# Attention maxima: pairs of query tiles in two two-bank slots, and the products issued before the fourth score block

### Which function is being tuned?

```python
# S = 4096 tokens, D = 256, H = 16 heads of 16
xn = _layernorm(x)
qkv = xn @ c_attn_w + c_attn_b
scores = jnp.einsum('bhqd,bhkd->bhqk', q, k) / jnp.sqrt(jnp.float32(hd))
scores = jnp.where(causal[None, None], scores, mask_value)
attn = jax.nn.softmax(scores, axis=-1)
...
attn = jnp.where(div_heads[None, :, None, None], scaled, attn)
out = jnp.einsum('bhqk,bhkd->bhqd', attn, v)
...
x = x + attention(xn) + experts(xn)
```

### What was edited?

Query tiles are taken two at a time: the ring psM becomes two slots of two banks, and m_ready and m_done count pairs. VectorE reduces a pair with one instruction over 2 x 512 columns when both halves have the full width, and with two instructions on the diagonal. TensorE issues the halves of a pair apart, spread over the four steps of a quad; it waits for the slot before the first half and signals after the second. In quads with four whole score blocks the previous quad's products are issued after the third score block (n == 2) in place of after the fourth; in the others they stay last. ScalarE takes o_keep ahead of a quad's first exponential in place of behind its second, and o_copy ahead of the quad's last exponential in place of behind it. The weights by which `spread()` deals out the tiles change too.

```diff
@@ -44,19 +44,20 @@
 
 
 HALF = NT // 2
-TILES_LATE = [(i, c) for c in range(NCH - 1, -1, -1) for i in range(max(4 * c, HALF), NT)]
-TILES_EARLY = [(i, c) for c in range(NCH // 2 - 1, -1, -1) for i in range(4 * c, HALF)]
+TILES_LATE = [(i, c) for c in range(NCH - 1, -1, -1) for i in range(max(4 * c, HALF), NT, 2)]
+TILES_EARLY = [(i, c) for c in range(NCH // 2 - 1, -1, -1) for i in range(4 * c, HALF, 2)]
 NTL = len(TILES_LATE) + len(TILES_EARLY)
 LATE_OVER = NQ - 6
 START = 1
 CREDIT = 2
 RING = 3
-MAX_RING = 4
-
-
-def tile_width(tile):
+MAX_RING = 2
+
+
+def tile_widths(tile):
+
     i, c = tile
-    return min(CH, (i + 1) * P - c * CH)
+    return [min(CH, (row + 1) * P - c * CH) for row in (i, i + 1)]
 
 
 def ends_tile(u):
@@ -67,17 +68,17 @@
 def spread():
 
 
-    COST, NORMALIZE, FINISH = 64, 700, 1200
+    COST, NORMALIZE, FINISH = 96, 0, 1200
     for ahead in range(len(TILES_EARLY)):
         stream = TILES_EARLY[ahead:] + TILES_LATE + TILES_EARLY[:ahead]
         early_end, late_end = len(TILES_EARLY) - ahead, NTL - ahead
-        total = sum(tile_width(t) + COST for t in stream) + NCH * NORMALIZE + 2 * FINISH
+        total = sum(sum(tile_widths(t)) + COST for t in stream) + NCH * NORMALIZE + 2 * FINISH
         beside, t, spent = [], 0, 0
         for u in range(NQ):
             spent += NORMALIZE if ends_tile(u - 3) else 0
             first = t
             while t < NTL and (spent < total * (u + 1) / NQ or u == NQ - 1):
-                spent += tile_width(stream[t]) + COST
+                spent += sum(tile_widths(stream[t])) + COST
                 t += 1
                 if t in (early_end, late_end):
                     spent += FINISH
@@ -873,7 +874,7 @@
                 nm2 = sb("nm2", [P, PARTS + 1, NT], F16, scope=scope)
                 mT = sb("mT", [(PARTS + 1) * NT, P], F16, scope=scope)
                 psS = scope.enter_context(nc.psum_tensor("psS", [P, RING, CH], F32))
-                psM = scope.enter_context(nc.psum_tensor("psM", [P, MAX_RING, CH], F32))
+                psM = scope.enter_context(nc.psum_tensor("psM", [P, MAX_RING, 2, CH], F32))
                 psO = scope.enter_context(nc.psum_tensor("psO", [P, CH], F32))
                 aug_ones, pads = sem("aug_ones"), sem("pads")
                 loaded, late_half_loaded = sems("loaded"), sem("late_half_loaded")
@@ -898,8 +899,8 @@
                 assert 3 <= TURN_EARLY < TURN_LATE < NQ - 1 and QUADS[TURN_EARLY + 2][0] > NCH // 2
                 block = scope.enter_context(nc.Block())
 
-                FIRST_TURN = len(TILES_LATE) + M_LINKS + 1
-                assert FIRST_TURN + 2 < len(FIRST_TILES)
+                FIRST_TURN = len(TILES_LATE) + M_LINKS
+                assert FIRST_TURN < len(FIRST_TILES)
 
 
                 FIRST_UNITS, HEAD_UNITS = len(FIRST_TILES) + 1, NTL + 2
@@ -920,7 +921,7 @@
 
                 def negm_at(slot):
 
-                    return psM[:, slot, :].bitcast(F16)[0:(PARTS + 1) * NT, 0:P]
+                    return psM[:, slot, 0, :].bitcast(F16)[0:(PARTS + 1) * NT, 0:P]
 
                 def heads(eng, step):
 
@@ -964,6 +965,8 @@
                 widths = [[sum(w for n, _, w in places(u) if n == m) for m in range(places(u)[3][0] + 1)] for u in range(NQ)]
                 first_unit = [sum(len(w) for w in widths[:u]) for u in range(NQ + 1)]
                 NU = first_unit[NQ]
+
+                PRODUCTS_AT = [2 if len(w) == 4 else 3 for w in widths]
 
                 def before(n):
 
@@ -1076,7 +1079,13 @@
                         i, c = tile
 
                         dve.wait_ge(m_ready, START + n + 1)
-                        dve.tensor_reduce(mxp[:, i, c:c + 1], psM[:, slot, 0:tile_width(tile)], AX, ALU.max).then_inc(m_done, 1)
+                        first, second = tile_widths(tile)
+                        if first == second:
+                            ins = dve.tensor_reduce(mxp[:, i:i + 2, c], psM[:, slot], AX, ALU.max)
+                        else:
+                            dve.tensor_reduce(mxp[:, i, c:c + 1], psM[:, slot, 0, 0:first], AX, ALU.max)
+                            ins = dve.tensor_reduce(mxp[:, i + 1, c:c + 1], psM[:, slot, 1, 0:second], AX, ALU.max)
+                        ins.then_inc(m_done, 1)
 
                     def finish(n, late, tiles, part):
 
@@ -1166,12 +1175,12 @@
                     def step(h, j, g, i):
                         for u in range(NQ):
                             last, before_last = back(h, j, u, 1), back(h, j, u, 2)
+                            if before_last and ends_tile(before_last[2]):
+                                o_keep(before_last[0], before_last[2])
                             for m in range(len(widths[u])):
+                                if m == len(widths[u]) - 1 and last and ends_tile(last[2]):
+                                    o_copy(last[0], last[2])
                                 exp(h, u, m)
-                                if m == 1 and before_last and ends_tile(before_last[2]):
-                                    o_keep(before_last[0], before_last[2])
-                            if last and ends_tile(last[2]):
-                                o_copy(last[0], last[2])
 
                     passes(act, step)
                     o_keep(H - 1, NQ - 2)
@@ -1199,20 +1208,23 @@
                                             tile_position=(r, 0))
                         return ins
 
-                    def tile(n, slot, jg, tile):
+                    def tile(n, slot, jg, tile, part):
 
                         i, c = tile
-                        w = tile_width(tile)
+                        i, w = i + part, tile_widths(tile)[part]
                         diagonal = c == i // 4
 
-                        pe.wait_ge(m_done, START + n + 1)
+                        if part == 0:
+
+                            pe.wait_ge(m_done, START + n + 1)
                         r = take_group()
                         rows = slice(r, r + PAIRS * HD)
-                        ins = pe.matmul(psM[:, slot, 0:w], qa[jg][rows, i * P:(i + 1) * P], ka[jg][rows, c * CH:c * CH + w],
+                        ins = pe.matmul(psM[:, slot, part, 0:w], qa[jg][rows, i * P:(i + 1) * P], ka[jg][rows, c * CH:c * CH + w],
                                         start=True, stop=not diagonal, tile_position=(r, 0))
                         if diagonal:
-                            ins = add_mask(psM[:, slot, w - P:w], maskS, r, slice(0, P))
-                        ins.then_inc(m_ready, 1)
+                            ins = add_mask(psM[:, slot, part, w - P:w], maskS, r, slice(0, P))
+                        if part == 1:
+                            ins.then_inc(m_ready, 1)
 
                     def scores(h, j, u, g):
 
@@ -1275,7 +1287,8 @@
 
                             pe.wait_ge(loaded[0], START + FIRST_LOAD)
                         n = t + (t > FIRST_TURN)
-                        tile(n, n % MAX_RING, 0, at_tile)
+                        for part in range(2):
+                            tile(n, n % MAX_RING, 0, at_tile, part)
                         if t == FIRST_TURN:
                             turn_negm(0, t + 1, (t + 1) % MAX_RING)
 
@@ -1286,12 +1299,13 @@
                             last, before_last = back(h, j, u, 1), back(h, j, u, 2)
                             for n in range(4):
 
-                                for t, of_next in tiles[n * len(tiles) // 4:(n + 1) * len(tiles) // 4]:
-                                    if t == LATE_AT:
+                                for at in range(2 * n * len(tiles) // 4, 2 * (n + 1) * len(tiles) // 4):
+                                    (t, of_next), part = tiles[at // 2], at % 2
+                                    if t == LATE_AT and part == 0:
 
                                         pe.wait_ge(loaded[1 - j], START + FIRST_LOAD + LOAD * i)
                                     unit = t + turns_before(u)
-                                    tile(before_head + unit, max_slot(j, unit), 1 - j if of_next else j, STREAM[t])
+                                    tile(before_head + unit, max_slot(j, unit), 1 - j if of_next else j, STREAM[t], part)
                                 if u == 0 and n == 0:
 
                                     pe.wait_ge(negm_loaded, START + NEGM_LOAD * (2 * h + 1))
@@ -1302,8 +1316,8 @@
                                 scores(h, j, u, n)
                                 if n == 1 and before_last and ends_tile(before_last[2]):
                                     turn(before_last[0], before_last[2])
-                            if last:
-                                products(*last)
+                                if n == PRODUCTS_AT[u] and last:
+                                    products(*last)
                             unit = done_in(u + 1, g) - 1 if u + 1 < NQ else None
                             if u == TURN_EARLY:
                                 turn_negm(2 * h + 1, before_head + unit, max_slot(j, unit))
```

### What does the profiler show before the change?

How to read it: one execution, slowest core, us unless ns; L and a number is a source line. 1 busy time by engine, 2 the same in 40 slices (tenths; PEclk the granted TensorE clock), 3 DMA queues, 4 the chain that set the end, 5 groups by cost and what they waited for, 6 DMA issues and landing times. The chain is left out here.

```text
span 2473.3 us, 56285 instructions
## 1 busy us (share of the span) xinstructions
PE 2211.4 (89%) x16851; PEld 1181.7 (48%) x16852; DVE 1576.4 (64%) x2931; ACT 1377.3 (56%) x2707; POOL 486.6 (20%) x644
## 2 busy tenths in 40 slices
PE   6565999999985999999999999999999999999987
PEld 5225999999971233333334333333343333333335
DVE  6522222222215998897897987888889789789604
ACT  1231211111110377787786777777777777777872
POOL 1362322222224002102012020120220211204000
PEclk9787999999995699999998999999999999999988
DMA  8593111111102001101101011010110100001002
GB/s 314 108 123 65 34 38 36 36 36 36 38 26 64 1 14 34 30 19 29 30 19 35 14 34 28 19 29 22 27 34 15 34 27 21 29 22 33 2 1 68
DMA packets 74412, 100.47 MB, mean 41 GB/s; under 512 B 16266, under 2 KB 54936, under 8 KB 73976
## 3 DMA queue, kind: packets, MB, share of 16 engines
q1 hardware_dynamic: 59880, 71.29, 11.1%
q0 software_dynamic: 10064, 21.94, 3.2%
q10 hardware_dynamic: 4224, 4.19, 0.5%
HBM read 70.70 MB, written 26.15 MB: 39 GB/s over the span
## 5 line engine op out<-in xcount | busy, mean ns | idle before, releaser
L1079 DVE TENSOR_REDUCE mxp<-psM 128x1 f32<-128x512 f32 (+2 forms) x2304 | 1324.3, 639 | 251.8 <-PE psM L1211 131.2
L1150 ACT ACTIVATE probs<-psS 128x512 f32<-128x512 f32 (+1 forms) x2192 | 1132.2, 594 | 412.8 <-PE psS L1231 309.1
L1231 PE MATMUL psS<-qa,ka 50*128 50x512 f16 (+3 forms) x2304 | 694.9, 373 | 53.0 <-ACT probs L1150 49.7
L1211 PE MATMUL psM<-ka,qa 48*128 48x512 f16 (+2 forms) x2304 | 668.9, 379 | 64.9 <-DMA ka<-qk_scratch 35.3
L1253 PE MATMUL psO<-probs,vh 128*32 128x512 f32 (+2 forms) x5056 | 592.3, 549 | 2.3 <-ACT attn L1163 2.0
L1211 PEld LDWEIGHTS psM<-ka,qa 48*128 48x128 f16 x2304 | 173.3, 95 | 483.3 <-DVE mxp L1079 379.6
L1231 PEld LDWEIGHTS psS<-qa,ka 50*128 50x128 f16 x2304 | 178.8, 94 | 302.7 <-ACT probs L1150 277.7
L822 PEld LDWEIGHTS psH<-xgT,w_now 128*128 128x128 f32 x2272 | 266.4, 193 | 3.5
L822 PE MATMUL psH<-xgT,w_now 128*128 128x128 f32 x2272 | 266.6, 276 | 0.0
L759 DVE COPY xgT<-psX 128x256 f32<-128x256 f32 x71 | 30.2, 425 | 351.1 <-PE psX L810 351.1
L1063 POOL COPY vh<-v_all 128x544 f32 x14 | 9.4, 671 | 1087.6 <-PE psO L1253 1087.6
(11 more groups left out here) (145 smaller groups left out, 1360.8 us busy)
## 6 DMA issues: line engine op xcount, KB each, us to landing
w_sb<-w SPq DMA_DIRECT2D x16, 1024.0 KB, 10.2
y_scratch<-wv SPq DMA_DIRECT2D x71, 128.0 KB, 1.7
qa<-qk_scratch SPq DMA_DIRECT2D x116, 64.0 KB
ka<-qk_scratch SPq DMA_DIRECT2D x116, 64.0 KB
w_sb<-x SPq DMA_DIRECT2D x8, 512.0 KB, 5.1
xn_scratch<-w_sb ACTq DMA_DIRECT2D x8, 512.0 KB, 5.4
qk_scratch<-s_st SPq DMA_DIRECT2D x16, 256.0 KB, 10.5
qk_scratch<-work SPq DMA_DIRECT2D x16, 256.0 KB, 10.6
```

What stands on the lines that cost most here:

```text
L1079: dve.tensor_reduce(mxp[:, i, c:c + 1], psM[:, slot, 0:tile_width(tile)], AX, ALU.max).then_inc(m_done, 1)
L1150: act.activation(probs[u % 2][:, m, 0:w], psS[:, n % RING, 0:w], ACT.Exp).then_inc(exp_done, 1)
L1211: ins = pe.matmul(psM[:, slot, 0:w], qa[jg][rows, i * P:(i + 1) * P], ka[jg][rows, c * CH:c * CH + w], start=True, stop=not diagonal, tile ...
L1231: ins = pe.matmul(out_at[:, col:col + w], ka[j][rows, kb * P:(kb + 1) * P], qa[j][rows, (qt + 1) * CH - w:(qt + 1) * CH], start=True, stop ...
```

### How long did it take before?

| | before |
|---|---|
| time, median of 3 runs | 2485.5 us (2483.32 to 2486.52) |
| profiled execution: its time, its span | 2474.99 us, 2473.3 us |
| TensorE matmul busy | 2211.4 us (89%) |
| VectorE busy | 1576.4 us (64%) |
| ScalarE busy | 1377.3 us (56%) |
| L1079, maxima of psM (VectorE) | 2304 instructions, 1324.3 us busy, 251.8 us idle before them |
| L1150, exponentials (ScalarE) | 2192 instructions, 1132.2 us busy, 412.8 us idle before them |
| L1253, products (TensorE) | 5056 matmuls, 592.3 us busy |
| granted TensorE clock, mean | 0.945 |

### What happened to the run time?

Slower: a run takes 9.9% more time than it did.

The kernel after takes 2728.6 us (median of 4 runs, 2717.72 to 2736.42), the kernel before 2484.8 us (4 runs): ratio 1.0991, 95% interval 1.0951 to 1.103. It is 244 us slower, where 105 us were forecast. The profiled execution has a span of 2716.0 us against 2473.3 us.

The account below looks back on a forecast made before the run. No engine alone bounds the attention stage; a new two-slot ring loop takes 3.0 us a quad against 2.51. Net +7 us a head over 15 heads gives +105 us, a few given back: 2590 us, range 2530 to 2645.

Parts of the forecast that it names:

- The new loop: Attention quads with two tile pairs: the two-slot ring's round trip through both halves, products and maximum, 3.0 us against 2.51.
- the old loop: Ordinary attention quad before: TensorE and ScalarE wait on each other, 2.51 us; early products cut it, alone allowing about 2.1 us.
- The other side of the prediction: Late half doesn't bind as VectorE catches up in lighter quads; 0.25 us x 28 x 15 gained, about 2390 us; faster 0.11.
- the count per head: Attention head: 24 quads at +0.5 us, +12 us, less credits, plus diagonal losses; net +7 us a head, over 15 heads.
- one-pair quads: Attention quads with one tile pair, claimed to gain about 0.3 us each.
- the turns of the output: Turns of the attention output, hidden in TensorE's wait before, claimed to give back about 4 us a head.
- Quads on the diagonal: Attention quads whose products stay last, claimed to lose about 0.2 us each.
- the 0.15 us of the prediction: VectorE's maximum of a pair: one instruction in place of two, claimed to save only about 0.15 us of the round trip.

### Why the direction was right and the size wrong

**The main cause.** The kernel is slower because the two halves of a tile pair lie on both sides of the products while the ring has only two slots. A quad's second pair gets its first half when its slot is free, then the third score block and 1.0 us of products follow, then the second half, and only then may VectorE begin its 1.22 us maximum, whose end frees the slot for the next quad. The round trip in the trace of the kernel after: 0.06 us from the end of the maximum to the first half (1567.91 + 1.22 to 1569.19), 0.40 to the products (1569.19 to 1569.59), 0.99 to the second half (1566.49 to 1567.48, one quad earlier), 0.43 to VectorE's start (1567.91), 1.22 for the maximum: 3.10 us, exactly the measured period, against 2.50 us before. Shown by experiment: with both halves issued together ahead of the products and nothing else changed, the kernel took 2513.4 us in place of 2728.6 us, and the quad 2.39 us. In the kernel before, the pairs alone (products and ScalarE's order as they were) cost 37 us, and early products with ScalarE's new order but single tiles gained 12 us; only together do they cost 244 us.

**The new loop, named right and sized nearly.** The prediction added up this same round trip and forecast 3.0 us; measured is 3.10. The missing 0.1 us lies between first half and products: the half goes out 0.08 us ahead of its score block, and the sum counted the block alone.

**A first step that failed: the old loop was not cut.** The prediction said that before, a quad is paced by a loop of TensorE and ScalarE (the quad's first exponential, the fourth block, the products, the next quad's first block), that early products cut it, and that alone they would let a quad come near 2.1 us. With the products moved and single tiles the quad took 2.42 us in place of 2.50, because the same loop goes on one block earlier. The third block waits, in the ring of three banks, for the previous quad's last exponential. By the rows of the kernel before with early products and ScalarE's new order: last exponential 0.60 us (from 1430.26), 0.05 to the third block (1430.91), 0.31 to the products (1431.22), 1.01 to the fourth block (1432.23), 0.45 to the next last exponential (1432.68). The sum is 2.42 us, the measured period. It is read from the rows and was not tried by an experiment; VectorE's four maxima at one every 0.60 us take 2.40 us, nearly as long. The other side of the prediction rested on this gain too: it put it at 0.25 us a quad, measured is 0.08. (Its sum, 0.25 x 28 x 15 = 105 us, leads to 2380 us and not to 2390.)

**The step that made the time wrong: the count per head.** The forecast was +7 us a head, from 24 quads at +0.5 us less credits for one-pair quads and for the turns of the output. With the quads that are left (five of one pair, seven on the diagonal) its own terms come to about +8. Measured is +16.0 us a head. It treated a head as one repeated quad with small corrections. Below, a row is the quads of one query chunk, (6, 2) is the quad of row 6 with two quads ahead of it, and the sums of the first three points include low clock.

- Ordinary quads, four whole blocks and third or later in their row: +9.9 us a head from 15 of them, so 0.66 each and not 0.5. Twelve of them have two pairs. The two with three pairs lost more, 1.1 us ((6, 2): 2.48 to 3.57 us) and 1.5 us ((7, 6): 3.34 to 4.80 us). With the pairs alone they took 3.52 and 3.66 us: at (6, 2), which had only three single tiles before, the place of the products makes no difference, at (7, 6) early products add 1.1 us. With both halves issued together they took 2.67 and 4.02 us.
- The last four quads of a head: +4.8 us, where the sum had next to nothing. ScalarE's timeline there, kernel after, shows one reason:

```profile
1522.78 0.62 ACT L1159 ACTIVATE probs<-psS 128x512 f32<-128x512 f32 x1
1524.97 0.22 ACT L1172 COPY attn<-psO 128x68 f32 x1 [1.57 <-PE psO L1274]
1525.16 1.57 ACT L1159 ACTIVATE probs<-psS 128x512 f32<-128x512 f32 x3
...
1527.07 0.64 ACT L1159 ACTIVATE probs<-psS 128x512 f32<-128x512 f32 x1
1529.64 0.22 ACT L1172 COPY attn<-psO 128x68 f32 x1 [1.92 <-PE psO L1274]
```

  Rows are one or two quads long here, so a turn falls in nearly every quad, and ScalarE now waits for it (1.57 and 1.92 us) before the quad's first exponential. The prediction gave ScalarE's new order no term. With ScalarE's old order put back in the kernel after, these four quads cost 2.3 us more than before in place of 4.8; so the new order is about half of it. The pairs alone cost 1.7 us here, early products with ScalarE's new order and single tiles 1.2 us.
- Quads on the diagonal of rows 7 to 3: +2.1 us a head, where the forecast had 0.2 us each, 1.0 in all. The two of them with two pairs went from 2.02 to 2.84 us.
- The granted clock: no term at all, measured 1.9 us a head (16.0 us against 14.1 at full clock).

In one class the forecast was too high. The first two quads of rows 7 to 2, at +0.5 us each for the new loop less 4 us for the turns, came to about +1 to +2 us together, and measured 0.8 us less than before. In most rows the first quad takes 3.46 in place of 2.4 to 2.6 us and the second 2.16 in place of 3.2 to 3.6 us.

**The clock.** Granted clock of the kernel after around a head's end (span; then length, and busy time with count of PE, PEld, DVE, ACT, POOL; granted clock, DMA share, GB/s):

```profile
1520.00:1530.00 10.00, 8.41 (x81) 4.63 (x81) 5.45 (x8) 5.87 (x14) 1.94 (x5) 1.00 0.18 57
1530.00:1537.00 7.00, 6.95 (x31) 1.17 (x31) 3.95 (x5) 3.99 (x8) 3.73 (x6) 0.52 0.25 77
```

TensorE had been busy for 8.41 of 10 us with stops of at most 0.93 us, then ran at half rate: eight product matmuls took 1.93 us in place of 1.07. The stretch 1564 to 1604 us had it busy for 32.33 of 40 us, which is less, and kept the full clock. In the kernel before it looks different. Its clock fell six times in heads 2 to 15, once every two heads, and each time right behind a stop of TensorE of 2.1 to 2.8 us:

```profile
1526.91 0.38 PE L1211 MATMUL psM<-ka,qa 48*128 48x512 f16 x1 [2.37 <-issue]
```

These six stops are there in the kernel after as well, but its clock fell 23 times, 17 of them with no stop over 1.13 us in the 10 us before. The Trainium skill, "TensorE: Matmul & The Clock Gate" (section "A second HAM failure mode: psum-queue depth-cycling"), describes a kernel in which TensorE idles briefly between groups of matmuls often enough that the clock goes back and forth. Those 17 falls agree in kind, the six of the kernel before do not. The low clock took 3.7 us a head before, 10.0 after, and 24.9 with ScalarE's old order in the kernel after. In the kernel after the clock is the smaller part, about 1.9 of 16.0 us a head; in the kernel before with the products alone moved it was 4.0 of 7.3 us a head (6.7 us between mean and full-clock sum, 2.7 before).

**The instruction itself.** By their records the wide maximum takes 1221 ns and two of 512 columns 2 x 683 ns. But neighbours overlap: where they follow each other directly, the wide ones start every 1.14 us and the narrow ones every 0.60 us, so that the pair saves 0.06 us and not the 0.15 us of the prediction. The Trainium skill, "VectorE: DVE Perf Modes" (section "The TRN2 errata"), gives 120 cycles plus one per column at 0.96 GHz for a PSUM source; an estimate from that is 1192 ns for 1024 columns and 658 ns for 512, within 4% of the recorded durations. The saving was worth nothing here, since VectorE was idle part of the time before.

**The repeated gap.** The Trainium skill, "Perfetto Trace Analysis" (section "Optimization Strategy"), says that the same gap repeated on an engine that should be full can mean too few buffers or tiles of the wrong size. VectorE's 0.75 us once every 3.10 us is such a gap. It agrees only in part: with the same two buffers and the same tiles the gap was gone from the ordinary quads once the halves were issued together (five maxima in 6.12 us).

### What carries over to other kernels?

When a buffer is filled in parts, add up its round trip with everything that stands in program order between its first and last part; here 1 us of other work between them counted in full, and a ring of two did not hide it. When a loop between two engines is cut at one place, look for the same loop one step on: here the products moved by one block and the period by 0.08 us. Before summing over a repeated unit, list its kinds (here ordinary, row start, diagonal, three-pair and end of head) and measure each in the trace before. Changes of order on two engines that trade waits have to be tried with each other: early products alone cost 4.8%, with ScalarE's order fitted to them they gained 0.5%.

### What did the runs show of the hardware?

The granted clock reacted to small changes of order that leave TensorE's work the same. Mean granted clock from 1000 to 2400 us was 0.98 before, 0.95 after, and 0.93 in the kernel before with only the products moved:

```profile
1000.00:2400.00 1400.00, 1282.75 (x10527) 509.18 (x10526) 1106.52 (x2030) 999.55 (x2020) 219.34 (x349) 0.93 0.08 24
```

TensorE was busy there for 1282.75 of 1400 us, 92%, more than the 82% of the kernel after, and yet spent more time at the low clock (matmuls at the low clock are themselves longer, so the share is a little high). Its clock fell 51 times in heads 2 to 15 against 6 before, 45 of them with no stop of TensorE over 0.73 us in the 10 us before, and 11.3 of the 15.4 us a head at the low clock lie in the row starts. What it is about the row starts that lets the clock fall stays open; it was not isolated.
